# Spreading the experts' products over the steps of a recurrent scan with other weights

**Profiler page.** One profiled execution on the slowest core, in us unless ns is written; L12 is line 12 of the kernel. 1 busy time (PEld: TensorE's weight loads), 2 busy tenths in 40 slices (PEclk: granted clock), 3 DMA queues, 4 the chain that ended last, 5 costly groups with the idle time before them and its releaser, 6 DMA issues.

```text
span 1473.6 us, 17729 instructions
## 1 busy us (share of the span) xinstructions
PE 1266.0 (86%) x4990; PEld 919.5 (62%) x4990; DVE 1251.9 (85%) x1559; ACT 894.3 (61%) x1972; POOL 1174.7 (80%) x626
## 2 busy tenths in 40 slices
PE   3876677989988988989998997999989998989987
PEld 2552222777766857866776766775867676746556
DVE  6589989899979997989889997999889988977853
ACT  4543435676857666676767675776757574645531
POOL 0444868788999889987999889988999799987840
PEclk8567887999999998999999999999999999979989
DMA  5764455787597758975798768886888579466641
GB/s 176 248 225 139 147 180 174 259 247 221 172 341 246 221 153 254 295 257 181 211 308 246 231 183 283 257 274 186 262 275 269 173 208 307 146 201 214 207 129 54
DMA packets 151554, 322.68 MB, mean 219 GB/s; under 512 B 21384, under 2 KB 36112, under 8 KB 146080
## 3 DMA queue, kind: packets, MB, share of 16 engines
q1 hardware_dynamic: 132256, 269.77, 54.8%
q0 software_dynamic: 13056, 41.95, 12.3%
q10 hardware_dynamic: 6144, 9.83, 1.9%
HBM read 256.61 MB, written 39.71 MB: 201 GB/s over the span
## 4 chain that ended last, share of the span: by engine, by line
POOL 33%; issue 28%; PE 15%; DVE 6%; ACT 3%; DMA 0%; POOLq 0%; DVEq 0%; ACTq 0%
POOL hxc L793 16%; POOL dbu L782 11%; PE prod L1074 10%; DVE state L1481 4%; POOL hxc L801 2%; PE prod L1126 2%; PE prod L1269 1%; PE prod L1270 1%; POOL dt L814 1%; POOL dtu L821 1%; POOL slot_x L767 1%; ACT late L1040 1%; DVE hxc L1437 1%; ACT state L869 1%; POOL hxc L808 1%
## 5 line engine op out<-in xcount | busy, mean ns | idle before, releaser
L1481 DVE TENSOR_TENSOR_SCAN state<-state,carry,dbu 128x512 f32<-128x512 f32 x512 | 657.7, 1284 | 92.5 <-ACT state L869 57.3
L782 POOL TENSOR_TENSOR dbu<-dtu,bb 128x1024 f32<-128x1024 f32 x244 | 599.7, 2464 | 50.9 <-DVE state L1481 50.5
L793 POOL TENSOR_TENSOR hxc<-hxc 128x1024 f32<-128x1024 f32 x155 | 374.9, 2419 | 96.9 <-DVE hxc L1437 96.8
L869 ACT ACTIVATE state<-dt,par 128x512 f32<-128x512 f32 x512 | 352.7, 692 | 55.7 <-DVE hxc L1437 40.6
L1437 DVE TENSOR_TENSOR hxc<-state,cb 128x512 f32<-128x512 f32 x512 | 353.8, 691 | 36.8 <-DVE state L1481 1.0
L1074 PE MATMUL prod<-late 128*128 128x256 f32 x1136 | 273.7, 399 | 50.3 <-DMA late<-moe 29.2
L1074 PEld LDWEIGHTS prod<-late 128*128 128x128 f32 x1136 | 230.6, 206 | 89.6 <-issue 60.2
L1074 PE MATMUL prod<-xsT,late 128*128 128x256 f32 (+1 forms) x1280 | 264.8, 362 | 14.5 <-DVE xc L1504 6.6
L1074 PEld LDWEIGHTS prod<-xsT,late 128*128 128x128 f32 x1280 | 224.8, 194 | 56.1 <-issue 20.3
L1126 PE MATMUL prod<-hxc,ident 128*128 128x512 f32 x212 | 120.8, 703 | 34.0 <-DVE hxc L1437 27.8
L867 ACT COPY carry<-state 128x1 f32<-128x1 f32 x384 | 60.8, 158 | 141.9 <-DVE hxc L1437 134.0
(11 more groups left out here) (171 smaller groups left out, 1321.9 us busy)
## 6 DMA issues: line engine op xcount, KB each, us to landing
cb<-bc_rows SPq DMA_DIRECT2D x256, 256.0 KB, 4.5
bb<-bc_rows SPq DMA_DIRECT2D x244, 256.0 KB, 5.3
late<-moe SPq DMA_DIRECT2D x80, 512.0 KB, 5.6
late<-moe SPq DMA_DIRECT2D x40, 1024.0 KB, 6.6
hxc<-hxc POOLq DMA_DIRECT2D x36, 512.0 KB, 7.5
slot_x<-xc SPq DMA_DIRECT2D x18, 512.0 KB, 5.3
xs<-slot_x SPq DMA_DIRECT2D x31, 256.0 KB, 5.8
slot_y<-ys ACTq DMA_DIRECT2D x31, 256.0 KB, 5.4
```

Of the source, the lines that this page charges most:

```text
L782: nc.gpsimd.tensor_tensor(dbu[:, v % 3, :, :], dtu[:, n % 2, 2 * h:2 * h + 2, :], b, ALU.mult).then_inc(dbu_ready, 1)
L793: nc.gpsimd.tensor_tensor(hxc[:, to, :, :], hxc[:, to, :, :], hxc[:, piece, :, :], ALU.add).then_inc(summed, 1)
L869: nc.scalar.activation(state[:, k % STATES, :], dt[:, (2 * n + h) % 3, k % 2, :], ACT.Exp, scale=par[:, P_ALOG + col(k):P_ALOG + col(k) + ...
L1481: nc.vector.tensor_tensor_scan(state[:, k % STATES, :], state[:, k % STATES, :], dbu[:, v % 3, c, :], carry[:, n % 2, col(k):col(k) + 1], ...
```

**Starting point.**

| | before |
|---|---|
| median of 3 runs | 1469.25 us (1466.75 to 1470.96) |
| the profiled execution | 1475.34 us |
| its span | 1473.6 us |
| TensorE, matmuls | 1266.0 us (86%) |
| VectorE | 1251.9 us (85%) |
| GpSimd | 1174.7 us (80%) |
| ScalarE | 894.3 us (61%) |
| mean granted TensorE clock | 0.913 |

**Task.**

```python
xc = silu(conv4(xp) + conv_b)                       # 4 taps along time
dt = softplus(x_dbl[..., :16] @ dt_proj_w.T + dt_proj_b)
h  = h * exp(dt * A) + (dt * xc) * B_t              # 16 states, 512 channels, 2048 tokens
y  = sum_s(h * C_t) + xc * D;  y = y * silu(z);  s1 = x + y @ out_proj_w.T
s  = s1 + silu(rmsnorm(s1) @ mlp_w1.T) @ mlp_w2.T
hidden = relu(xn @ w1[e] + b1[e]);  expert = hidden @ w2[e] + b2[e]   # top 2 of 8
x  = x + s * silu(sum_k(gate_k * expert_k))
```

**Modification.** Only the cost table changes. A key is matched by the first two letters of an event's name, for the kinds M, A and C alone. `CV` are the three conv taps of each channel group that VectorE does, `SL` the gate behind them, `TR`, `T1` and `MT` transposes, `DN` the experts' second layer. Keys that are not in the table cost nothing.

```diff
-COST = {"UP": 4, "MT": 1, "DN": 9, "TR": 1, "IN": 4, "XD": 8, "DT": 2, "Z": 4, "OU": 8, "T1": 1,
-        "M1": 4, "M2": 8}
+COST = {"UP": 4, "MT": 2, "DN": 8, "TR": 2, "IN": 4, "XD": 8, "DT": 2, "Z": 4, "OU": 8, "T1": 2,
+        "M1": 4, "M2": 8, "CV": 2, "SL": 2}
```

**Predicted.** The prediction took no single engine to bound the kernel, only local waits. Over six blocks, +6 to +18 us from denser waits less 0 to 6 us given back made about +9, so 1478 us, range 1453 to 1500.

**Effect.** The edit cost 2.5% of the run time.

| | before | after |
|---|---|---|
| median | 1468.0 us (1466.75 to 1470.96, 4 runs) | 1506.82 us (1498.62 to 1507.51, 4 runs) |
| ratio | | 1.0249, 95% interval 1.0209 to 1.0288 |
| the profiled execution, its span | 1475.34, 1473.6 us | 1507.51, 1505.7 us |
| TensorE, VectorE, ScalarE, GpSimd busy | 1266.0, 1251.9, 894.3, 1174.7 us | 1269.7, 1251.0, 896.2, 1175.2 us |
| mean granted TensorE clock | 0.913 | 0.909 |

What follows compares the result with a forecast made beforehand.

Steps and rivals of the forecast that it cites:

- No single engine bounds: Mid-kernel, VectorE owes 126 us of a block of about 165 us, TensorE is busy about nine tenths; local waits end stretches.
- Some 22 units leave steps 16 to 39: In steps 15 to 39, expert work falls from about 72 to about 50 units per block, moving to the other 40.
- That stretch gives back 1 us a block at most: Steps 15 to 39, which expert work leaves, shorten by 1 us at most, as VectorE still owes some 61 us there.
- the sum: Forecast arithmetic: VectorE owes some 61 us in steps 15 to 39; six blocks give +6 to +18 less 0 to 6.
- waits like the one in the profile: In steps receiving expert work, waits like TensorE's 4.82 us for expert weights become denser, costing 1 to 3 us per block.
- The 9.7 us of products that I had moved per block: The 22 units of expert work leaving steps 15 to 39, at 0.44 us of TensorE time each.
- The decays are late because they stand behind the copy of ys: ScalarE sits 7.69 us before the copy of ys; decays stand behind it, so VectorE's next scan comes 5.20 us late.
- Pricing MT, TR and DN rightly: Correct costs for these transposes and the experts' second layer in the table were claimed worth about nothing.
- The other side: Taps delay decays through ScalarE's conv work; its stalls shrink 2 us a block, about 1457 us; faster by over 0.3% had 0.30.

**Why the prediction was wrong: the price of a full stretch.**

The main cause: counting VectorE's taps and gates as work took 22 of 76 units of expert work per block (a unit is about 0.44 us of TensorE: four first-layer pieces of 4 units each took 7.07 us) out of steps 16 to 39, where they were hidden, and dealt them to steps in which TensorE had little room and waited for single-buffered expert weights. On the chain of work that ended last, TensorE thereby took the place of GpSimd: it has 29% after and 15% before, GpSimd 22% and 33%. With the new entries for taps and gates alone the kernel took 1501.1 us, with the other new prices alone 1470.9, against 1468.0 before and 1506.8 after. With every reload of expert weights left out, the changed kernel took 1471.3 and the unchanged one 1458.3 us, so the loss shrank from 38.8 to 13.1 us: two thirds of it need the loads. (Times of single stretches below are those of the profiled executions, added up over the six blocks that carry experts throughout; these executions are 32 us apart.)

Point by point:

- **No single engine bounds, and what ends a stretch is local.** Borne out, with one engine left out. The busy time of every engine stayed within 0.3%, and the time grew by 2.5%. A block took 160.9 us, where the prediction had about 165. But the prediction weighed VectorE and TensorE alone, and in the dense 24 steps around a block's start GpSimd was the fullest before: in the two blocks looked at it was busy for 57.6 of 59.5 and 59.4 of 59.4 us, TensorE for 54.1 and 51.8. The Trainium skill, "Perfetto Trace Analysis", section Optimization Strategy, says that a kernel can have regimes with different most-contended engines, and that interleaving them may help. This trace agrees: in steps 16 to 39 VectorE had some 57.6 us of work in 60 us, in the dense 24 steps around the block's start 49.5 in 59.5 us, and the change took TensorE's work away from the stretch in which VectorE was fullest, where it had been hidden.
- **Some 22 units leave steps 16 to 39.** Borne out, 22.0 by the positions (76.3 to 54.3; the prediction had 72 to 50). It had all of them go to the other 40 steps of the same blocks; 16 units in all went to the last block.
- **That stretch gives back 1 us a block at most.** Borne out: 367.6 to 364.4 us in six blocks, half a microsecond each. VectorE was busy for some 57.6 us there, where the sum had some 61.
- **Where the units go, waits like the one in the profile become denser, 1 to 3 us a block that aren't made up.** This is the step that failed, by its size. Steps 0 to 15 and 40 to 63 grew by 17.7 and 13.3 us, 5.2 us a block on average, and the last block lost 5.1 us too, though the sum counted only six. I had priced a few more waits of the known kind. There were not more of them (32.6 us of TensorE for weights, before and after). In steps 0 to 15 TensorE's idle time stayed (21.3 and 20.4 us), its busy time grew by 18.6 us and the time by 17.7. In steps 48 to 55 its busy time grew by 19.8 us, its idle time fell from 10.0 to 0.7, and the time grew by 10.5. In the worst wait TensorE's wait grew by 1.1 us (5.31 to 6.45) and that of the scan behind it by 4.9 (6.39 to 11.32). The 9.7 us of products that I had moved per block were the better measure: added products first filled what gap TensorE had, and the rest came out as time (5.2 of 9.7 us a block). A late load also costs more than its wait, which the prediction had nowhere. After waits of 5.31 and 6.45 us the sixteen products behind took 6.19 and 6.09 us at a granted clock of 0.59 and 0.60. Without the reloads they took 3.69 us at 1.00, and TensorE's busy time in steps 0 to 15 of the changed kernel fell by 11.0 us, as much as its idle time (10.7). In the unchanged kernel the busy time there fell by 7.9 us.
- **The decays are late because they stand behind the copy of ys, an expert tile's output, on ScalarE.** This is true of what the trace shows and wrong as a cause. With the copy taken two steps later the changed kernel took 1508.7 us, and the wait of 110.5 us in front of the copy had moved to the experts' relus (27.8 to 91.8 us). TensorE's lateness decides: here whichever ScalarE instruction needed it next passed it on, and the scans still waited 94.2 us for decays, against 103.6.
- **Pricing MT, TR and DN rightly is worth nothing.** Borne out, 1470.9 us, ratio 1.0021 (0.9998 to 1.0044).
- **The other side, taps that delay decays, so that sparing those steps evens them out at 1457 us.** It did not show: the 24 steps with the taps hardly changed, and ScalarE's wait in front of the copy of ys grew from 97.5 to 110.5 us.

What the prediction did not have at all is the softplus. In four of six blocks the new order put 2.5 to 3.2 us of experts' relus around ScalarE's exp and ln passes, and from the scan of step 54 to that of step 55 the six blocks took 28.8 us and not 19.5. With the weight reloads left out of both kernels it was 27.4 and not 19.6 us, which is 7.8 of the 13.1 us that then remained. With these relus taken three steps later on ScalarE, behind that decay, the step was back at 19.5 us, so they do lengthen it; but the kernel became 13.6 us slower (1484.9 for 1471.3 us), as TensorE then waited for them. Moving the experts' events of steps 51 and 52 to step 53, with the reloads left out, cost the unchanged order 13.1 us and gained the changed one nothing. TensorE was busy for 121.0 of the 121.7 us of steps 48 to 55 after the change, so at this spot the relus and a full TensorE are not told apart. This part of the loss is located, but that it could be had back is not shown. Also open is how the loads' share divides between TensorE's wait, the lower clock behind it and their traffic.

**What to carry to other kernels.**

When work of one engine is dealt out over the steps of another's loop, price a step by the work of the engine being dealt out. Work of a second engine that runs beside it was room here, not load, and adding the two costs moved the work out of the very steps that hid it. Before pricing such a move, look at every engine in the stretch that receives it, and at how much idle time the moved work's engine has there: start from the moved busy time less what those gaps can take up (more than half of it came out as time here), and don't price it as a few more of the visible waits. And a wait that the trace names in front of one instruction need not be caused by that instruction's place: in this kernel taking it later only handed the wait to the next one in line.

The Trainium skill, "Trainium Kernel Development and Optimization", section Best Practices, advises double buffers so that transfers overlap with compute. No run here has a second buffer for the weights. What the reloads cost with one, their traffic included, depended on the order of the work: leaving them out was worth 9.7 us in one order and 35.5 us in the other.

**What the runs showed of the hardware.**

Softplus by exp and ln costs ScalarE two table loads of 1.28 us each time, one ahead of the ln pass and one ahead of the next decay. All blocks but the last have it, for the block that follows. The Trainium skill, "ScalarE: Activation LUTs", section What ACT_TABLE_LOAD costs, gives about 1283 ns for the load, and the trace agrees. That section adds a drain of about 1380 ns at every switch, and the timeline doesn't show that as a gap: the load that starts at 554.39 us ends at 555.67, and the decay starts at 555.69. The measurement decides: here a switch held ScalarE 1.28 us. I had not expected this spot to be so tight: with the relus around it, a scan waited 3.25 us for its decay, and without them 0.94 us.

TensorE's granted clock fell in a wait. After 5.31 and 6.45 us without a product, sixteen products took 6.19 and 6.09 us at a mean granted clock of 0.59 and 0.60. In the changed kernel without the reloads the same sixteen took 3.69 us at 1.00, with 0.94 us of idle time in front of them.
